# Writing the softmax shift of a cross-attention kernel into four rows by ScalarE instead of one row by a transfer

**Profile.** The page is one execution under the profiler, slowest core; times in us unless marked ns, Lnnn a source line. Parts: engine busy times, 40 slices in busy tenths (PEclk is TensorE's granted clock), DMA queues, the critical chain, the costliest instruction groups (busy, mean ns, idle before and its releaser), DMA issues.

```text
span 1244.8 us, 17297 instructions
## 1 busy us (share of the span) xinstructions
PE 1061.4 (85%) x5874; PEld 645.4 (52%) x5874; DVE 868.6 (70%) x1565; ACT 603.6 (48%) x1014; POOL 444.3 (36%) x407
## 2 busy tenths in 40 slices
PE   3657996989999999989999986689999999999986
PEld 2447995655665566655665552234444444444432
DVE  4556753677777777767777774288877788777783
ACT  4765542444444444444444542145555455555454
POOL 0003310343444434343444443143333343433431
PEclk9667998899999999999999996699999999999997
DMA  9603666455445554455445542000011110111100
GB/s 320 212 2 106 209 249 174 114 137 148 124 118 132 149 139 120 126 138 144 117 124 137 150 110 77 8 26 19 33 35 34 34 35 18 34 35 34 35 18 17
DMA packets 72959, 124.23 MB, mean 100 GB/s; under 512 B 9064, under 2 KB 43368, under 8 KB 72744
## 3 DMA queue, kind: packets, MB, share of 16 engines
q1 hardware_dynamic: 71848, 122.93, 35.2%
q10 hardware_dynamic: 1024, 0.21, 0.1%
HBM read 91.20 MB, written 31.69 MB: 99 GB/s over the span
## 4 chain that ended last, share of the span: by engine, by line
PE 33%; DVE 26%; issue 15%; DMA 14%; ACT 9%; POOL 4%; SPq 0%; ACTq 0%; DVEq 0%; POOLq 0%
DMA q_st<-shift_sb 10%; PE banks L536 6%; PE banks L562 6%; PE banks L500 5%; DVE h_sb L1345 5%; DVE neg_max L1227 3%; DVE xm_sb L1309 3%; PE banks L573 3%; PE banks L464 3%; ACT probs L861 3%; POOL hw_sb L1052 2%; DVE sc L1353 2%; PE banks L493 2%; DMA x_sb<-in_x_dram 2%; PE banks L583 2%
## 5 line engine op out<-in xcount | busy, mean ns | idle before, releaser
L1227 DVE TENSOR_REDUCE neg_max<-banks 100x2 f32<-100x724 f32 x256 | 233.6, 913 | 126.7 <-PE banks L536 126.5
L1019 POOL TENSOR_TENSOR psum<-probs 128x800 f32<-128x800 f32 x64 | 120.9, 1890 | 333.7 <-ACT probs L861 333.7
L861 ACT ACTIVATE probs<-banks 128x800 f32<-128x800 f32 (+1 forms) x192 | 160.6, 837 | 89.1 <-PE banks L562 89.0
L1052 POOL TENSOR_TENSOR hw_sb<-h_sb,lnw_sb 128x512 f32<-128x512 f32 x100 | 127.2, 1272 | 209.3 <-DVE h_sb L1345 206.2
L536 PE MATMUL banks<-k_st,q_st 101*100 101x362 f32 x512 | 144.6, 364 | 34.0 <-ACT probs L861 24.6
L562 PE MATMUL banks<-q_st,k_st 102*128 102x400 f32 (+1 forms) x384 | 116.4, 385 | 21.4 <-DMA q_st<-shift_sb 18.3
L1023 POOL TENSOR_TENSOR psum<-psum,probs 128x800 f32<-128x800 f32 x64 | 121.5, 1899 | 9.2
L536 PEld LDWEIGHTS banks<-k_st,q_st 101*100 101x100 f32 x512 | 73.0, 170 | 90.3 <-issue 44.4
L692 PE MATMUL banks<-gate_t,xq_t 128*128 128x512 bf16 x400 | 103.7, 382 | 17.5 <-DVE h_sb L1345 15.6
L933 ACT ACTIVATE sq_sb<-h_sb 128x1024 bf16<-128x1024 f32 x50 | 52.9, 1058 | 118.8 <-DVE h_sb L1345 118.8
L1233 DVE RECIPROCAL rden<-banks 128x100 f32<-128x100 f32 x128 | 98.5, 773 | 10.3 <-PE banks L583 10.3
(11 more groups left out here) (137 smaller groups left out, 1911.8 us busy)
## 6 DMA issues: line engine op xcount, KB each, us to landing
q_st<-q_scratch SPq DMA_DIRECT2D x96, 200.0 KB, 3.6
k_st<-k_scratch SPq DMA_DIRECT2D x96, 181.0 KB
ctx_sb<-in_ctx_dram SPq DMA_DIRECT2D x64, 256.0 KB, 5.1
ctx_sb<-in_ctx_dram SPq DMA_DIRECT2D x32, 210.0 KB, 5.5
x_sb<-in_x_dram SPq DMA_DIRECT2D x32, 200.0 KB
q_scratch<-q_hi SPq DMA_DIRECT2D x8, 800.0 KB, 4.6
q_scratch<-q_lo SPq DMA_DIRECT2D x8, 800.0 KB, 6.3
xr_sb<-in_x_dram SPq DMA_DIRECT2D x25, 256.0 KB, 2.9
```

The costliest lines, as they stand in the source:

```text
L861: nc.scalar.activation(probs[0:k, t, 2 * h * QCOL:2 * (h + 1) * QCOL].rearrange("p (g q) -> p g q", g=2), score[0:k, 2 * h:2 * h + 2, 0:QC ...
L1019: nc.gpsimd.tensor_tensor(psum2[0:TILE_N[0], part], probs[0:TILE_N[0], 0, part], probs[0:TILE_N[0], 1, part], ALU.add).then_inc(s["psum_ha ...
L1052: nc.gpsimd.tensor_tensor(hw_sb[:, part], h_sb[:, k % 2, part], lnw_sb[:, part], ALU.mult).then_inc(s["f_hw"], 1)
L1227: nc.vector.tensor_reduce(neg_max[0:S, h, :, r], score[0:S, 2 * h:2 * h + 2, 0:KP], AX_X, ALU.max, negate=True).then_inc(s["max_done"], 1)
```

**Starting point.**

| | before |
|---|---|
| time, median of 3 runs | 1243.63 us |
| time of the profiled execution | 1246.6 us |
| span of the profile | 1244.8 us |
| mean granted TensorE clock | 0.946 |
| TensorE busy | 1061.4 us (85%) |
| VectorE busy | 868.6 us (70%) |
| ScalarE busy | 603.6 us (48%) |
| GpSimd busy | 444.3 us (36%) |
| chain that ended last: TensorE, VectorE, no known wait, transfers, ScalarE | 33%, 26%, 15%, 14%, 9% |
| of it, the transfer into `q_st` from `shift_sb` | 10% |

**Task.**

```python
x = x + attention(layernorm(x), ctx, ctx, mask)     # 16 query heads in 4 groups, 4 heads (HPG) a group
x = x + ffn(layernorm(x))                           # gate, up, rms_norm, down, 8-bit activations, ternary weights

# attention, for each batch:
scores = einsum("qghd,kgd->ghqk", Q, K) + slope * (k - q)   # masked keys: the smallest float
w = softmax(scores, axis=-1)                        # exp(scores - max over keys), then the sum
out = einsum("ghqk,kgd->qghd", w, V)
```

**Modification.** The turned maxima now come to lie on partitions 96 to 99 of PSUM, one head of the group on each: VectorE writes the maxima into columns 96 to 99 of a zeroed tile of 100 columns, and TensorE turns it once for each of the two groups. ScalarE then writes four rows of `q_st` (96 to 99) straight from PSUM, with one activation for each head; its scale, 0 or 1 on each partition, keeps that head's row and puts zeros into the other three. The copy `shift_sb` and its transfer are gone. The scores by query now run over the four rows as well, so that these rows must hold zeros at that time: a transfer from a scratch of zeros puts them with each batch's queries. Whoever waited for the one copy now waits for the four activations.

```diff
@@ -36,11 +36,10 @@
 QP = 127.0
 PIECES = 4
 AUG = 3
-AUG_AT = 96
+SHIFT_AT = 96
+AUG_AT = SHIFT_AT + HPG
 SLOPE_AT = AUG_AT + 2
-SHIFT_AT = AUG_AT + 5
-SQ_ROWS = SHIFT_AT
-ST_ROWS = SHIFT_AT + 1
+ROWS = AUG_AT + 2 + AUG
 QG = 4
 
 
...
@@ -86,6 +85,7 @@
 
     x_tok = x.rearrange("b s d -> (b s) d")
     out_tok = out.rearrange("b s d -> (b s) d")
+    zero_d = nc.dram_tensor("zero_scratch", [HPG, GROUPS * HPG * S], F32).ap()
     q_add_s = nc.dram_tensor("q_add_scratch", [H * (2 + AUG), S], F32).ap()
     aug_d = nc.dram_tensor("aug_scratch", [B, AUG, KP], F32).ap()
     k_d = nc.dram_tensor("k_scratch", [B, 2, P, KP], F32).ap()
...
@@ -163,8 +163,8 @@
         k_lo = att("k_lo", [P, KP], F32R)
         v_t = att("v_t", [P, KP], F32)
         v_sb = att("v_sb", [P, 3, NT, KV], F32)
-        neg_max = att("neg_max", [P, 2, 2, HPG], F32)
-        shift_sb = att("shift_sb", [P, 2, S], F32R)
+        neg_max = att("neg_max", [P, 2, 2, AUG_AT], F32)
+        shift_pick = att("shift_pick", [P, HPG], F32)
         rden = att("rden", [P, HPG, S], F32)
         stats = att("stats", [P, 6], F32)
         moments = att("moments", [P, 2, 2], F32)
...
@@ -296,6 +298,9 @@
             sp.dma_start(q_add_s, q_add_t[0:H * (2 + AUG), :].bitcast(F32)).then_inc(s["q_add_out"], 16)
             for i in range(3):
                 load_x(i)
+            sp.dma_start(zero_d.rearrange("h (k q) -> (h k) q", k=P // 4 // HPG),
+                         ctx_sb[96:P, 0, 2, 0:GROUPS * QCOL // 8]).then_inc(s["zero_out"], 16)
+            sp.wait_ge(s["zero_out"], 16)
             load_ctx(0)
             load_ctx(1)
             for h in range(2):
...
@@ -337,6 +342,8 @@
                     sp.dma_start(q_st[a * DH:(a + 1) * DH, par, :, :].bitcast(F32),
                                  q_d[g, n, :, b % QG, :].rearrange("(g d) q -> d g q", d=DH)
                                  ).then_inc(s[f"q_in{par}"], 16)
+                sp.dma_start(q_st[SHIFT_AT:AUG_AT, par, :, :].rearrange("p g q -> p (g q)").bitcast(F32),
+                             zero_d).then_inc(s[f"q_in{par}"], 16)
 
             def store_keys(b):
                 for n, (part, ready) in enumerate(((k_hi, "kh_saved"), (k_lo, "kl_saved"))):
...
@@ -484,7 +491,7 @@
                     elif b == 1:
                         pe.wait_ge(s["kl_saved"], 1)
                     else:
-                        pe.wait_ge(s["shift_saved"], 2 * (b - 2) + 1)
+                        pe.wait_ge(s["shift_put"], PUTS * (2 * (b - 2) + 1))
                 elif c == 1:
                     after(pe, s["v_saved"], 2 * b)
                 else:
...
@@ -506,7 +513,7 @@
             def project_k(b, c):
                 if c == 0:
                     pe.wait_ge(s["cl_saved"], DB * b + DB - 1)
-                    after(pe, s["shift_saved"], 2 * (b - 1))
+                    after(pe, s["shift_put"], PUTS * 2 * (b - 1))
                 if c == DB - 1:
                     pe.wait_ge(s["cl_saved"], DB * (b + 1))
                 project(b, c, 0, wk_hi, wk_lo, "k_ready")
...
@@ -526,15 +533,15 @@
                 par = b % 2
                 if h == 0 and r == 0:
                     pe.wait_ge(s[f"k_in{par}"], 16 * K_DMAS * (b // 2 + 1))
-                    pe.wait_ge(s[f"q_in{par}"], 48 * (b // 2 + 1))
+                    pe.wait_ge(s[f"q_in{par}"], 64 * (b // 2 + 1))
                     pe.wait_ge(s["q_add_in"], 32)
                 if r == 0:
                     after(pe, s["exp_saved"], exps_before(b - 1, h, NT))
                 else:
                     pe.wait_ge(s["max_done"], steps_before(b, h, r))
                 for g in (2 * h, 2 * h + 1):
-                    last = nc.tensor.matmul(score[0:S, g, 0:KP], q_st[0:SQ_ROWS, par, g, r * S:(r + 1) * S],
-                                            k_st[0:SQ_ROWS, par, g, :], start=True, stop=True)
+                    last = nc.tensor.matmul(score[0:S, g, 0:KP], q_st[0:ROWS, par, g, r * S:(r + 1) * S],
+                                            k_st[0:ROWS, par, g, :], start=True, stop=True)
                 last.then_inc(s["sq_ready"], 1)
 
             def transpose_shift(b, h):
...
@@ -543,25 +550,27 @@
                     if b + 1 < B:
                         pe.wait_ge(s["kl_saved"], b + 2)
                     else:
-                        pe.wait_ge(s["shift_saved"], 2 * b)
+                        pe.wait_ge(s["shift_put"], PUTS * 2 * b)
                 else:
                     if b + 2 < B:
                         pe.wait_ge(s["cl_saved"], DB * (b + 2) + 3)
                     else:
-                        pe.wait_ge(s["shift_saved"], 2 * b + 1)
-                nc.tensor.transpose(work(0)[0:2 * HPG, 0:S], neg_max[0:S, h, :, :].rearrange("p g r -> p (g r)"),
-                                    ident[0:S, 0:S]).then_inc(s["shift_ready"], 1)
+                        pe.wait_ge(s["shift_put"], PUTS * (2 * b + 1))
+                for g in range(2):
+                    last = nc.tensor.transpose(work(0)[0:AUG_AT, g * S:(g + 1) * S], neg_max[0:S, h, g, :],
+                                               ident[0:S, 0:S])
+                last.then_inc(s["shift_ready"], 1)
 
             def scores_by_key(b, h, t):
                 par = b % 2
                 if t == 0:
-                    pe.wait_ge(s[f"shift_in{h}"], 16 * (b + 1))
+                    pe.wait_ge(s["shift_put"], PUTS * (2 * b + h + 1))
                 else:
                     pe.wait_ge(s["exp_saved"], exps_before(b, h, t))
                 for g in (2 * h, 2 * h + 1):
                     last = nc.tensor.matmul(score[0:TILE_N[t], g, 0:QCOL],
-                                            k_st[0:ST_ROWS, par, g, TILE_AT[t]:TILE_AT[t] + TILE_N[t]],
-                                            q_st[0:ST_ROWS, par, g, :], start=True, stop=True)
+                                            k_st[0:ROWS, par, g, TILE_AT[t]:TILE_AT[t] + TILE_N[t]],
+                                            q_st[0:ROWS, par, g, :], start=True, stop=True)
                 last.then_inc(s["st_ready"], 1)
 
             def weigh_values(b, t):
...
@@ -861,15 +870,13 @@
                 nc.scalar.activation(probs[0:k, t, 2 * h * QCOL:2 * (h + 1) * QCOL].rearrange("p (g q) -> p g q", g=2),
                                      score[0:k, 2 * h:2 * h + 2, 0:QCOL], ACT.Exp).then_inc(s["exp_saved"], 1)
 
-            def save_shift(b, h):
+            def put_shift(b, h):
                 act.wait_ge(s["shift_ready"], 2 * b + h + 1)
-                after(act, s[f"shift_in{h}"], 16 * b)
-                after(act, s["st_ready"], exps_before(b - 2, h, NT))
-                nc.scalar.copy(shift_sb[0:2 * HPG, h, :], work(0)[0:2 * HPG, 0:S]).then_inc(s["shift_saved"], 1)
-                act.wait_ge(s["shift_saved"], 2 * b + h + 1)
-                nc.scalar.dma_start(q_st[SHIFT_AT:ST_ROWS, b % 2, 2 * h:2 * h + 2, :].rearrange("p g q -> p (g q)"
-                                                                                        ).bitcast(F32),
-                                    shift_sb[0:2 * HPG, h, :].bitcast(F32)).then_inc(s[f"shift_in{h}"], 16)
+                for r in range(HPG):
+                    nc.scalar.activation(q_st[SHIFT_AT:AUG_AT, b % 2, 2 * h:2 * h + 2, r * S:(r + 1) * S],
+                                         work(0)[SHIFT_AT:AUG_AT, 0:2 * S].rearrange("p (g q) -> p g q", g=2),
+                                         ACT.Copy, scale=shift_pick[SHIFT_AT:AUG_AT, r:r + 1]
+                                         ).then_inc(s["shift_put"], 1)
 
             for c in range(DB):
                 save_ctx(0, c)
...
@@ -1002,14 +1009,16 @@
             pool.wait_ge(s["split_lo"], SPLITS)
             pool.wait_ge(s["aug_in"], 16)
             pool.wait_ge(s["q_add_out"], 16)
-            nc.gpsimd.memset(k_st[AUG_AT:P, :, :, :].bitcast(F32), 1.0).then_inc(s["pool_init"], 1)
+            nc.gpsimd.memset(k_st[SHIFT_AT:P, :, :, :].bitcast(F32), 1.0).then_inc(s["pool_init"], 1)
             pool.wait_ge(s["pool_init"], 3)
             for i in range(LEAD, B):
                 inverse_deviation(i)
             for par in range(2):
                 pool.wait_ge(s[f"qd_in{par}"], 16 * NG)
+            nc.gpsimd.memset(neg_max[:], 0.0).then_inc(s["pool_init"], 1)
+            pool.wait_ge(s["pool_init"], 4)
             nc.gpsimd.memset(probs[96:P, 2, :], 0.0).then_inc(s["pool_init"], 1)
-            pool.wait_ge(s["pool_init"], 4)
+            pool.wait_ge(s["pool_init"], 5)
 
 
             def add_probs(b, h):
...
@@ -1224,7 +1233,7 @@
                 dve.wait_ge(s["sq_ready"], steps_before(b, h, r + 1))
                 if r == 0:
                     after(dve, s["shift_ready"], 2 * (b - 1) + h + 1)
-                nc.vector.tensor_reduce(neg_max[0:S, h, :, r], score[0:S, 2 * h:2 * h + 2, 0:KP], AX_X, ALU.max,
+                nc.vector.tensor_reduce(neg_max[0:S, h, :, SHIFT_AT + r], score[0:S, 2 * h:2 * h + 2, 0:KP], AX_X, ALU.max,
```

(23 more changed lines are left out.)

**Predicted.** It took the attention's chain, about 17.4 us a batch, as the bound. 1243.6 - 13 (transfer removed) + 13 (first pair's late bank) + 16 (second pair's) + 2 (memset, waits), less a few us of slack, gave 1256 us, range 1230 to 1279.

**After the run.** The kernel now needs 4.8% more time.

The kernel takes 1303.2 us (median of 4 runs, 1302.73 to 1305.38) against 1243.8 us before (4 runs): ratio 1.048, 95% interval [1.0455, 1.0504]. That is 59.4 us slower. All of it lies in the attention: from ScalarE's first hand-over of the maxima to its last, the trace of before runs from 213.9 to 772.3 us (558.4 us), the trace after from 215.5 to 833.1 us (617.6 us).

The account below looks back on a forecast made before the run.

Parts of the forecast that it names:

- ScalarE's four writes take 1.2 to 1.3 us: ScalarE, attention: one copy of 0.215 us becomes four activations, 1.2 to 1.3 us together, freeing the bank about 1 us later.
- the 0.3 of the estimate: ScalarE: 0.3 us for each activation of 200 columns, estimated from copies of 100 and 362 columns and the scale's 0.1 us.
- The transfer's wait is worth only 0.4 us a batch: First pair's key scores: removing the 4.04 us transfer gains only about 0.4 us, as the second context transpose stands ahead.
- the 13 us counted: Attention, first pair: the gain from removing the transfer, about 0.4 us a batch over 32 batches.
- For the first pair the late bank takes these 0.4 us back: First context transpose moves from 512.79 to about 513.75, key scores start at about 516.7; cost 13 us in the sum.
- 3.0 us of work: TensorE, first pair: some 3 us of work from the first context transpose to the key scores, today's 3.4 less idle.
- For the second pair 0.5 us a batch as a mean: Key projection delayed: nothing where VectorE's maxima set the pace, up to 1 us in other batches; 16 us in all.
- These two terms net of the gain: Late bank's cost for the first pair, 13 us, and second pair, 16 us, against 13 us gained by removing the transfer.
- The sum: Whole kernel: 1243.6 - 13 + 13 + 16 + 2 us, less a few us that slack swallows.
- The new memset and waits ahead of the first batch cost 2 us: Before the first batch: new memset and waits add 2 us; the transfer of zeros adds nothing.
- The few us taken off the sum: Whole kernel: a few us of the added time swallowed by slack, leaving 1256 us.
- the way to the other side: Faster case: four activations overlap to well under 1 us, bank back almost as before, 13 us kept: 1232 us; chance 0.22 faster.

**Why the prediction was wrong.**

The prediction was 1256 us, with a range up to 1279; slower was right, and by how much was not. The main cause of the 59 us is the PSUM bank of the turned maxima. Where one ScalarE copy of 0.2 us had read it, four writes now take 1.36 us, and TensorE, which needs the bank next for work that has nothing to do with the maxima, waits for it twice a batch, 27.4 and 25.2 us in all. In 20 of 31 batches the granted clock falls from 2.4 to 1.2 GHz after the second of these waits. With the turned maxima in banks that nobody asks for, and one VectorE instruction moved out of the way of that choice, the same four-row form took 1228.3 us, against 1245.6 us before and 1303.2 us after; with the bank held late in the kernel before by three more copies of ScalarE, the old form took 1314.4 us.

- *ScalarE's four writes take 1.2 to 1.3 us, and the bank is free about 1 us later.* Right in the sum, in part by luck: 1.36 us, and the context transpose starts 1.50 us after the first write began instead of 0.57 after the copy began. But one write takes 0.404 us, not the 0.3 of the estimate. The rows it was taken from give 0.31 us for 200 columns and 0.10 more for the scale, 0.41 in all; the scale, left out by the estimate's numbers, and the writes' overlap, left out too (one starts 0.32 us after the other), nearly cancel. The Trainium skill (ScalarE: Activation LUTs, "What ACT_TABLE_LOAD costs") gives, for 128 partitions, 186 ns and 0.833 ns an element of each partition, 93 ns more for a scale read from a tile, and an overlap of 93 ns from one to the next; an estimate from these figures is 1.5 us for four of 200. The trace has 404 ns for one, where these figures give 446, and 1.36 us for four.
- *The transfer's wait is worth only 0.4 us a batch, for TensorE has other work ahead of the key scores.* Right as a bound. With the bank free at once, the key scores of the first pair start 3.82 us after ScalarE's first write, before they started 4.29 us after its copy: 0.47 us. The four-row form with free banks and VectorE's order changed gains 17 us against the 13 us counted, but that is not 17 us for this wait: in the middle batches it gains 0.35 us each, about 10 us, and the rest is won in the first batch and the last two, for a reason that no run isolates.
- *For the first pair the late bank takes these 0.4 us back, and no more.* Too small. The key scores start 4.67 us after the first write, 0.38 us later than before, and the time from the first pair's hand-over to the second's grew from about 9.7 us (9.2 to 10.2) to 10.16 us in nearly every batch. The first context transpose does start 0.93 us later, as estimated, but of TensorE's idle time between it and the key scores only about 0.55 us closed up (3.72 us from one to the other became 3.17), where the estimate had 3.0 us of work from the one to the other.
- *For the second pair 0.5 us a batch as a mean, nothing where VectorE's maxima set the pace.* Too small. In batches at full clock the time from the second pair's hand-over to the next batch's first grew from about 7.8 to 8.6 us, and no batch between the first and the last escaped it: the key projection stands in TensorE's order ahead of the scores that VectorE waits for, and VectorE's idle time before its maxima rose from 126.7 to 158.0 us. These two terms net of the gain, forecast at 16 us or 0.5 us a batch, are 1.2 us in each middle batch of the kernel whose idle time was filled with useless matmuls (18.7 us a period, 17.5 before). That kernel's attention takes 584.7 us, 26.3 us more than before; its first and last batches are some 10 us shorter than before and hide the rest.
- *The sum has no term for the clock.* This is the step that failed; that the two terms above were too small comes on top. The prediction priced waits at their own length and took TensorE's rate as given. With TensorE's idle time ahead of the key projection filled by four useless matmuls, the kernel came from 1303.2 to 1273.2 us with the bank back as late as before the filling: 30 us, half of the loss, were paid in matmuls at 1.2 GHz, and without them the time lies inside the range. The trace shows it as 301 ns from one matmul of 362 columns to the next where it was 166 (medians). The Trainium skill (TensorE: Matmul & The Clock Gate, Part 1) has the columns divided by 1.2 GHz, or by 2.4 GHz and 2.5 ns more; an estimate from this is 302 and 153 ns. The trace agrees with the first and is 13 ns over the second.
- *The new memset and waits ahead of the first batch cost 2 us, the transfer of zeros nothing.* Right: the first hand-over of the maxima moved from 213.9 to 215.5 us, and no wait for that transfer is in the list of TensorE's waits. The few us taken off the sum (1261.6 us) for slack appear in no run.

The order of the rivals was right in kind: the way to the other side was named as a bank that comes back almost as before, and a free bank is what gave 1228.3 us, by other banks and not by faster writes.

**What to carry to other kernels.**

Before a slow but patient hand-over is exchanged for a quick one that takes longer to read its source, ask who wants the source's buffer next: here a transfer that TensorE waited 16.2 us for was cheaper than activations in a bank for which it waited 52.6 us. Price a new wait of TensorE not only by its length but by the matmuls behind it, which may run at half clock; matmuls that nobody reads, put into the gap, are a test of that in one run. And when a buffer is moved to end one wait, look at the order of its other readers, for with the turned maxima in other banks, one reciprocal ahead of a split decided between 1258 and 1228 us.

**What the runs showed of the hardware.**

In the kernel after the change, TensorE's waits of 0.3, 0.3 and 0.8 us in a row, with no wait for the bank longer than 1.2 us anywhere, were enough to bring the granted clock from 2.4 to 1.2 GHz in 20 of 31 batches (four matmuls put into the last gap ended it in all 20), while in the others the same waits did not; why these and not those, the traces don't settle. In the kernel with the maxima in other banks and VectorE's order unchanged, whose longest waits were 1.5 us, nine periods, every third, were 19.0 to 19.1 us among ones of 17.8, with a stretch at half clock in each.
